# The second set of projections turned by transfers through DRAM in place of TensorE transposes

## What was changed

For images 2 to 7, the second set is no longer transposed by PE in the chain. One slot after a group's projections are copied into `raw`, ACT issues eight transfers that write rows 7 to 13 of each 16-row block to a DRAM tensor in pieces of 512 bytes. At slots 39 and 63 ACT issues one transfer that reads half of the channels back, channel on the partition axis, into `beta` rows 7 to 13. The products of the chain read `beta` directly, at slots 5, 6, 10 and 14. ACT waits for the writes before it overwrites `raw`; PE waits for the reads before the first chain step that needs them. The copy of the turned projections keeps only the first set. The initial passes for images 0 and 1 stay as they were.

```diff
+AT_MOVE = {s + 1: g for s, g in ((15, 0), (23, 1), (27, 2), (35, 3), (39, 4), (47, 5), (55, 6), (59, 7))}
+AT_FETCH = {39: 0, 63: 1}
+LATE_BM = {5: 0, 6: 1, 10: 2, 14: 3}
...
                 if s == AT_SPEC:
                     bank_free("spec", q)
+                    if q >= 2:
+                        pe.wait_ge(moved_in, 16 * CH * (q - 1))
...
-                if s in AT_BT:
+                if s in AT_BT and q < 2:
...
-                if s in AT_BM:
+                if s in AT_BM and q < 2:
...
+                if s in LATE_BM and q >= 2:
+                    i = LATE_BM[s]
+                    bank_free("bm", q, i)
+                    pe.wait_ge(moved_in, 16 * CH * (q - 1))
+                    for r in range(2 * i, min(2 * i + 2, NR)):
+                        for h in range(CH):
+                            last = mm(ps[:, A, C * (r % 2):C * (r % 2 + 1)], beta[:, NR + r, P * h:P * (h + 1)],
+                                      wrg_sb[:, h, :], start=(h == 0), stop=(h == CH - 1))
                     last.then_inc(a_mm, 1)
...
+            def raw_free():
+
+                if groups_out[0]:
+                    act.wait_ge(moved_out, 16 * 8 * groups_out[0])
+
             def front_raw(b, g):
                 bank_full("raw", b, g)
+                raw_free()
                 copy(raw[:], ps[:, A, :]).then_inc(a_read, 1)
+
+            def front_move(b, g):
+
+                act.wait_ge(a_read, at_a["raw", b, g] + 1)
+                for k in range(8):
+                    first = 16 * k + NR
+                    act.dma_start(moved_d[b, g, :, k].rearrange("i r m -> r i m"),
+                                  raw[first:first + NR, :].rearrange("r (i m) -> r i m", m=P)).then_inc(moved_out, 16)
+                groups_out[0] += 1
+
+            def front_fetch(b, h):
+                act.wait_ge(moved_out, 16 * 8 * groups_out[0])
+                act.dma_start(beta[:, NR:2 * NR, P * h:P * (h + 1)],
+                              moved_d[b, 4 * h:4 * h + 4].rearrange("g i k r m -> (g i k) r m")).then_inc(moved_in, 16)
 
             def front_turned(b, g):
                 bank_full("turn", b, g)
-                copy(beta[:, :, 32 * g:32 * (g + 1)],
-                     ps[:, A, :].rearrange("p (c r) -> p r c", r=16)[:, 0:2 * NR, :]).then_inc(a_read, 1)
+                copy(beta[:, 0:NR, 32 * g:32 * (g + 1)],
+                     ps[:, A, :].rearrange("p (c r) -> p r c", r=16)[:, 0:NR, :]).then_inc(a_read, 1)
...
+                    if s in AT_FETCH:
+                        front_fetch(f, AT_FETCH[s])
                     if s in AT_RAW:
                         front_raw(f, AT_RAW[s])
                     if s in AT_TURN:
                         front_turned(f, AT_TURN[s])
+                    if s in AT_MOVE:
+                        front_move(f, AT_MOVE[s])
...
+    moved = nc.dram_tensor("moved", (NB, FG, 4, 8, NR, P), F32).ap()
```

More of the change, by code:

```diff
@@ L122, in a_order @@
                     items.append((name, q, 0))
-            for at, name in ((AT_BT, "bt"), (AT_BM, "bm"), (AT_INIT, "init"), (AT_GT, "gt")):
+            for at, name in ((AT_BT if q < 2 else {}, "bt"), (AT_BM if q < 2 else LATE_BM, "bm"), (AT_INIT, "init"),
+                             (AT_GT, "gt")):
                 if s in at:
@@ L226, in tables, with build @@
     }
-def build(nc, xn_d, xc_d, xm_d, w1a, w1b, b1, w2, b2, wrt, wrg, tab, out):
+def build(nc, xn_d, xc_d, xm_d, w1a, w1b, b1, w2, b2, wrt, wrg, tab, moved_d, out):
     with ExitStack() as ctx:
@@ L319, in build @@
         gamma_done, pad_set = sem("gamma_done"), sem("pad_set")
+        moved_out, moved_in = sem("moved_out"), sem("moved_in")
         dve_step = sem("dve_step")
@@ L563, in chain @@
                                       start=(h == 0), stop=(h == CH - 1))
+                    last.then_inc(a_mm, 1)
+                if s in LATE_BM and q >= 2:
[6 more added lines that the diff above has]
+                                      wrg_sb[:, h, :], start=(h == 0), stop=(h == CH - 1))
                     last.then_inc(a_mm, 1)
@@ L668, in bank_full @@
                 act.wait_ge(a_mm, at_a[name, b, i] + 1)
+            groups_out = [0]
+            def raw_free():
+                if groups_out[0]:
+                    act.wait_ge(moved_out, 16 * 8 * groups_out[0])
             def front_raw(b, g):
                 bank_full("raw", b, g)
+                raw_free()
                 copy(raw[:], ps[:, A, :]).then_inc(a_read, 1)
+            def front_move(b, g):
[9 more added lines that the diff above has]
+                              moved_d[b, 4 * h:4 * h + 4].rearrange("g i k r m -> (g i k) r m")).then_inc(moved_in, 16)
             def front_turned(b, g):
                 bank_full("turn", b, g)
-                copy(beta[:, :, 32 * g:32 * (g + 1)],
-                     ps[:, A, :].rearrange("p (c r) -> p r c", r=16)[:, 0:2 * NR, :]).then_inc(a_read, 1)
+                copy(beta[:, 0:NR, 32 * g:32 * (g + 1)],
+                     ps[:, A, :].rearrange("p (c r) -> p r c", r=16)[:, 0:NR, :]).then_inc(a_read, 1)
             def first_raw(b, g):
@@ L710, in chain @@
                     copy(raw[:, 0:width], ps[:, A, 0:width]).then_inc(a_read, 1)
-                if s in AT_BM:
-                    i = AT_BM[s]
+                at_bm = AT_BM if q < 2 else LATE_BM
+                if s in at_bm:
+                    i = at_bm[s]
                     width = 512 if i < 3 else 256
@@ L1050 @@
     tab = {n: a for n, a in aps.items() if n not in own and n not in ("xn", "xc", "xm")}
-    build(nc, xn_d=aps["xn"], xc_d=aps["xc"], xm_d=aps["xm"], **own, tab=tab, out=out)
+    build(nc, xn_d=aps["xn"], xc_d=aps["xc"], xm_d=aps["xm"], **own, tab=tab, moved_d=moved, out=out)
     r = run_bass_kernel_spmd(nc, [{f"in_{n}": a for n, a in arrays.items()}], core_ids=[0])
```

## The computation

```python
xf = fftshift(fft2(x, norm='ortho'), axes=(-2, -1))
mag = abs(xf).mean(axis=1)
center = mag[:, h0:h0 + M, w0:w0 + M].reshape(B, M * M)
hid = relu(center @ w1 + b1)
params = hid @ w2 + b2
kern = _aniso_kernels(params)                 # 7 x 7 per image
stacked = concatenate([xf.real, xf.imag], axis=1)
filt = vmap(conv_one)(stacked, kern)          # zero padding of 3
real_f, imag_f = (filt[:, :C], filt[:, C:])
rr = einsum('bchw,oc->bohw', real_f, wr)
ii = einsum('bchw,oc->bohw', imag_f, wr)
out_f = ifftshift(complex(rr, ii), axes=(-2, -1))
return ifft2(out_f, norm='ortho').real + x
```

## Where the time went without the edit

| | before |
|---|---|
| median of three runs | 1754.94 us (1750.01 to 1757.95) |
| profiled execution: its time, its span | 1752.07 us, 1750.3 us |
| PE busy | 1676.9 us (96%) |
| DVE busy | 1024.9 us (59%) |
| POOL busy | 758.4 us (43%) |
| ACT busy | 596.8 us (34%) |
| moved by transfers | 541.51 MB in 149580 packets |
| PE's share of the chain that ended last | 92%, of it L463 52%, L562 3%, L554 1% |

### Its profile

The page is one execution under the profiler, slowest core; times in us unless marked ns, Lnnn a source line. Parts: engine busy times, 40 slices in busy tenths (PEclk is TensorE's granted clock), DMA queues, the critical chain, the costliest instruction groups (busy, mean ns, idle before and its releaser), DMA issues.

```text
span 1750.3 us, 35889 instructions
## 1 busy us (share of the span) xinstructions
PE 1676.9 (96%) x14658; PEld 1214.8 (69%) x14658; DVE 1024.9 (59%) x2205; ACT 596.8 (34%) x1017; POOL 758.4 (43%) x516
## 2 busy tenths in 40 slices
PE   4787999999999999999999999999999999999995
PEld 1345777777777777777777777777777777777774
DVE  0044776457754587456764577646774478655553
ACT  1333333333333332433333333333324333332221
POOL 0002445544445544434544443454544355555555
PEclk8988999999999999999999999999999999999998
DMA  9991999888898998979989889988889777788863
GB/s 369 374 402 53 337 345 348 310 312 316 325 381 285 318 335 335 358 277 343 353 309 337 303 314 353 360 304 309 328 324 364 258 258 253 267 286 301 304 236 132
DMA packets 149580, 541.51 MB, mean 309 GB/s; under 512 B 17394, under 2 KB 17657, under 8 KB 149418
## 3 DMA queue, kind: packets, MB, share of 16 engines
q1 hardware_dynamic: 112554, 404.99, 65.0%
q0 software_dynamic: 36864, 134.23, 19.4%
HBM read 404.94 MB, written 134.22 MB: 308 GB/s over the span
## 4 chain that ended last, share of the span: by engine, by line
PE 92%; SPq 2%; ACT 2%; DMA 2%; issue 1%; DVE 1%; POOL 1%; DVEq 0%; POOLq 0%
PE ps L463 52%; PE ps L492 8%; PE ps L513 8%; PE ps L480 7%; PE ps L425 5%; PE ps L562 3%; PE ps L452 1%; SPq L351 1%; PE ps L618 1%; DMA xn<-in_xn 1%; PE ps L436 1%; PE ps L627 1%; PE ps L554 1%; SPq L377 1%; POOL res L403 1%
## 5 line engine op out<-in xcount | busy, mean ns | idle before, releaser
L403 POOL TENSOR_TENSOR res<-res,zs 128x1024 f32<-128x1024 f32 x256 | 611.5, 2389 | 903.0 <-DVE res L979 608.9
L463 PE MATMUL ps<-wrt_sb,xc 128*128 128x256 f32 x4096 | 971.7, 386 | 0.0
L463 PEld LDWEIGHTS ps<-wrt_sb,xc 128*128 128x128 f32 x4096 | 755.2, 191 | 169.3 <-issue 65.7
L665 ACT ACTIVATE zs<-ps 128x512 f32<-128x512 f32 x512 | 305.5, 597 | 686.2 <-PE ps L463 684.6
L979 DVE TENSOR_TENSOR res<-res,ps 128x512 f32<-128x512 f32 x512 | 317.2, 681 | 378.0 <-PE ps L513 378.0
L966 DVE SCALAR_TENSOR_TENSOR zs<-zs,wt,ps 128x256 f32<-128x256 f32 x1024 | 412.3, 474 | 205.5 <-PE ps L492 204.8
L406 POOL DMA_DIRECT2D out<-res x256 | 146.7, 573 | 80.8 <-POOL res L403 69.5
L513 PEld LDWEIGHTS ps<-comb_sb,turned 32*128 32x128 f32 x4096 | 127.5, 188 | 45.2 <-issue 45.2
L513 PE MATMUL ps<-comb_sb,turned 32*128 32x128 f32 x4096 | 152.0, 285 | 2.8 <-DVE res L979 2.8
L492 PE MATMUL ps<-dsb,expand_sb 8*128 8x256 f32 x2048 | 146.6, 400 | 4.8 <-issue 3.3
L665 ACT ACTIVATE dsb<-ps 128x512 f32<-128x512 f32 x144 | 86.0, 597 | 160.0 <-PE ps L480 103.6
(11 more groups left out here) (123 smaller groups left out, 668.1 us busy)
## 6 DMA issues: line engine op xcount, KB each, us to landing
xc<-in_xc SPq DMA_DIRECT2D x256, 512.0 KB, 5.1
res<-in_xm SPq DMA_DIRECT2D x256, 512.0 KB, 6.4
out<-res POOLq DMA_DIRECT2D x256, 512.0 KB, 7.0
xn<-in_xn SPq DMA_DIRECT2D x224, 512.0 KB, 8.6
res<-in_xn SPq DMA_DIRECT2D x32, 512.0 KB, 13.9
fold_sb<-in_fold SPq DMA_DIRECT2D x1, 448.0 KB
spread_m_sb<-in_spread_m SPq DMA_DIRECT2D x1, 448.0 KB
comb_sb<-in_comb SPq DMA_DIRECT2D x1, 256.0 KB
```

The costliest lines, as they stand in the source:

```text
L403: nc.gpsimd.tensor_tensor(v, v, zs[:, t % ZS, :, :], ALU.add).then_inc(r_add, 1)
L463: last = mm(ps[:, pair, C * i:C * (i + 1)], xc[:, t % XS, h, P * n:P * (n + 1)], wrt_sb[:, h, :], start=(h == 0), stop=(h == CH - 1))
L665: return nc.scalar.activation(o, i, ACT.Copy)
```

## Expected

PE was taken to bound the kernel: 1754.9 us, less 13.4 us for the removed transposes, plus 2 us for waits, gave about 1743 us, range 1730 to 1773, with chances 0.50 faster, 0.25 within 0.5%, 0.25 slower.

## On the chip

Run time went up by 0.6%.

The kernel with the change takes 1763.37 us (median of eleven runs, 1757.02 to 1773.2) against 1753.44 us before (eleven runs, 1748.62 to 1757.95). The ratio is 1.006, with a 95% interval of 1.0044 to 1.0076: slower by about 10 us. The profiled execution of after took 1757.02 us, the fastest of its eleven, so its trace shows the losses at their smallest.

What follows compares the result with a forecast made beforehand.

Steps and rivals of the forecast that it cites:

- PE bounds the kernel, so what leaves its stream comes off the end: Between 600 and 800 us PE is busy 199.94 of 200 us; removed PE work shortens the kernel unless a wait returns.
- The transposes are worth 13.4 us: PE, images 2 to 7: 14 transposes fewer each, 3 x 0.60 + 0.44 = 2.24 us an image, 13.4 us in six.
- Eight issues take 2.6 to 5.2 us: ACT's stream, per group of channels: eight transfer issues at SP's 0.33 to 0.65 us each, 2.6 to 5.2 us.
- Most of this hides, since PE needs the second pair's bank only two pairs later; 2 us suffice for all waits: ACT's issues follow the first pair's copy; PE needs the next bank about two pairs later; 2 us allowed for waits.
- The traffic fits: Transfer engines, 0.89 busy: 11 MB more in 21,504 packets adds between little (by bytes) and 17% (162 ns a packet).
- ACT waits for the writes before it reuses its buffer; PE waits for the fetch: ACT may wait three slots later; PE waits at slot 3, some 13 us after the fetch's issue; within the 2 us.
- The strongest way to the other side: issues of 0.65 us, a stall of 0.8 us for each of 48 bursts, 1780 us: ACT issues of 0.65 us or more, transfer engines near saturation, stall PE 38 us, about 1780 us; chance of slower 0.25.

## Looking back

### Why the prediction was wrong

The main cause: each group's eight transfer issues occupy ACT for 2.7 to 4.6 us in one piece, and the PSUM copies and chain steps behind them in ACT's program order come late, so that PE waits. With one issue per group in place of the eight, and even more bytes, the kernel took 1746.5 us; the change takes 1763.4 us, and 1754.3 us is the time before. The measured time lies inside the range that I gave, 1730 to 1773 us, but the forecast was a kernel about 12 us faster, and it became about 10 us slower. Whether the same eight issues from another engine, or behind the second pair's copy, would hide was not tried.

- *PE bounds the kernel, so what leaves its stream comes off the end.* Right. With the transposes and all transfers gone, the kernel took 1740.1 us, 14.1 us less than before.
- *The transposes are worth 13.4 us.* Close in the total (14.1 us, with an interval of 11.6 to 17.0 us), but in part by luck. In the trace, the three units of four slots that held the transposes became 1.6 us shorter per image, and not 2.24 us: 9.6 us in six images. The row that I took for a stage of four (0.60 us) was another step's, the turn of a group (L452); the chain's own show 0.60 to 0.66 us. But the modelled lengths are not what PE gives up: in the trace of before the next matmul starts 0.49, 0.44, 0.49 and 0.37 us after the first transpose of a stage, 1.79 us an image. Of the 13.1 us between the two profiled spans, 3.3 us lie ahead of the first `spread` matmul, where nothing had been removed.
- *Eight issues take 2.6 to 5.2 us.* Right: median 0.323 us each, 2.8 us a burst, the longest 4.64 us.
- *Most of this hides, since PE needs the second pair's bank only two pairs later; 2 us suffice for all waits.* This is the step that failed. I counted the slack from the copy of the first pair and let the burst start there. Where a slot has both the turn of a group's projections and the transfers of its second set, the burst starts only after ACT has copied the turned projections, which PE makes later. In one such step (slot 36, at 879 us) the copy of the second pair started 3.03 us after it could and PE stood for 1.12 us. ACT's next duties in the chain were left out altogether, and they cost more: over the whole trace PE stood 3.8 us for the late copies into `zs`, but 6.9 us for the copies of transposed corrections into `turned`, which stand with another long copy behind the burst of slot 48, and 1.9 us for the copies of the filter tables (1.1 us each) behind the burst of slot 28; before, these waits were 0.7 us in all. Over one image the thirteen units of four slots that hold the transfers grew from 165.02 to 168.06 us. All in all the kernel with the change is 23 us slower than the one without transfers (1763.4 against 1740.1 us), where I had allowed 2 us.
- *The traffic fits.* It did. With one issue a group and 18.09 MB on ACT's queue in place of 11.02 MB, PE was idle for 1.1 us of 1000 us, against 0.8 us before. The bound of 17% does not come out of the row: 21,504 packets at 162 ns are 12% of the time of 16 engines over the span. The price of 162 ns was itself far too high for pieces of 512 bytes: with the change all packets of ACT's queue took 2.3%, and the transfer engines went from 0.89 to 0.92 between 600 and 800 us. Between the kernel with one issue and the one without transfers 6.3 us remain (1746.5 and 1740.1 us), but two of the former's six runs took 1740.35 and 1740.72 us. In the profiled executions the spans are 9.4 us apart, and 6.8 us of these already stand at the `spread` matmuls just ahead of the first transfer (194.04 and 187.27 us), so neither its traffic nor its issues made them; what did stays open.
- *ACT waits for the writes before it reuses its buffer; PE waits for the fetch.* Small: in the trace of after ACT waited three times for the writes, 7.0 us in total, and no wait of PE for the fetch is listed; what ACT's three waits cost the kernel was not separated.
- *The strongest way to the other side: issues of 0.65 us, a stall of 0.8 us for each of 48 bursts, 1780 us.* The right mechanism, with too high a threshold. Issues of 0.32 us were enough, at a mean loss of 23 / 48 = 0.5 us a group. At 0.56 us an issue, which the kernel that moves one row of seven happened to have, the time was 1840.7 us.

The Trainium skill's page "DMA: Bandwidth & Descriptors", section "Issuing engines are not separate DMA queues", says that starting transfers on several engines only saves the sequencer's time to initiate them, "which is usually small relative to the DMA itself". For a single transfer the trace agrees: with one issue a group, the issue took 0.366 us, and it was 3.8 us until the data had landed (medians). But here eight times 0.32 us in a row, on an engine with other deadlines, were the loss, and the transfers themselves were not. The Trainium skill's page "Perfetto Trace Analysis", section "DMA Instruction — HWDGE (DVE, Sync)", says that the profiled length of such an instruction is its issue and leaves out the movement of data. The trace agrees: transfers of 14 KB and of 7 KB show 0.323 and 0.322 us.

### What to carry to other kernels

An engine that is one third busy can still have no room for 3 us in one piece: ask which copy stands behind the new work in its program order, when that copy is due, and count from when the new work can start. Cost a transfer by its number of issues on the engine that issues it, apart from its bytes. If one pattern can take more rows than are needed, one larger transfer may be cheaper than eight exact ones: here 64% more bytes on that queue, with an eighth of the write issues, saved 17 us.

### What the runs showed that I had not expected

The length of an issue does not go by the bytes of its transfer. From seven partitions (14 KB, or 7 KB when cut in two) it took 0.32 us, from 128 partitions (256 KB) 0.366 us, and from one partition (2 KB) 0.56 us. Why the smallest is the slowest was not tried. Single issues with the change also took up to 1.86 us at a median of 0.323 us; what they wait for stays open. So does the spread of its runs, 16 us against 9 us before.
